# Cross-attention and experts: GpSimd's long operations in pieces, ScalarE normalises three batches, q is stacked by DMA

## The diff under test

For batches 1 to 3 ScalarE normalises x, as rstd * x + shift, with the shift from two small GpSimd operations more. For the same batches the place_q matmuls and their copies out of PSUM are gone: SyncE's queue copies the parts of q from q_hi and q_lo into q_st, by 12 DMAs of 32 rows and 2 KB each, and for batches 2 and 3 writes zeros first by 4 more. GpSimd splits the weights in 9 pieces each and adds bo in 4 per batch, in another order. TensorE waits for q_st_landed before the scores. All lists of steps are new; what follows are their beginnings, cut where a line is "...".

```diff
 PE_ORDER = """
-            v2@0 k0@1 k1@2 xt0@3 k2@4 k3@5 q0@3 v1@2 v3@4 v0@5 place_q0@3 place_q0@2 place_q0@4
-            sq0@3 place_q0@5 sq0@2 sq0@4 xt1@0 sq0@3 sq0@5 sq0@2 sq0@1 sq0@4 q1@0 sq0@5 sq0@2 sq0@3
-            sq0@1 sq0@4 sq0@5 place_q1@0 place_q1@2 sq0@3 sq0@1 place_q1@4 sq1@5 sq1@2 place_q1@3
...
+            v3@0 k0@1 xt0@2 k1@3 k2@4 k3@2 v1@1 q0@5 v0@1 xt1@3 v2@4 q1@3 place_q0@5 place_q0@1
+            place_q0@2 place_q0@5 sq0@1 sq0@3 sq0@2 xt2@4 sq0@1 sq0@5 sq0@3 sq0@2 sq0@4 q2@1 sq0@3
+            sq0@5 sq0@2 sq0@4 sq0@3 sq0@5 sq0@2 sq0@4 xt3@3 q3@3 max0@1 sq1@4 sq1@2 sq1@0 sq1@4
+            sq1@2 sq1@5 sq1@0 sq1@4 sq1@2 st0@1 st0@5 st0@0 sq1@4 sq1@1 st0@2 st0@5 sq1@4 st0@0
+            sq1@1 sq1@2 sq1@4 st0@5 st0@1 st0@0 st0@2 st0@4 st0@5 weigh0@1 weigh0 sq1@4 weigh0
+            max1@4 den0@1 sq2@3 sq2@5 sq2@2 inv0@1 sq2@0 st1@4 st1@3 st1@5 st1@2 st1@1 st1@0 st1@4
...
 DVE_ORDER = """
-            moments0 norm0 moments1 k0 k1 v2 k2 k3 v1 q0 v3 v0 norm1 sq0*9 q1 sq0*7 sq1*2 place_max0
-            sq1*14 moments2 place_max1 moments3 norm2 split_router0 norm3 den0 q2 q3 att0 wo0
...
+            moments0 norm0 moments1 k0 moments2 v1 k1 k2 k3 v0 q0 moments3 q1 v2 sq0*16 q2
+            place_max0 v3 split_router0 sq1*16 place_max1 q3 den0 sq2*4 att0 wo0 sq2*2 midnorm0 x2t0
...
 ACT_ORDER = """
-            ctx_rep1 ctx_rep2 ctx_rep0 ctx_rep3 k0 k1 xt0 k2 k3 q0 place_q0*4 xt1 q1 split_gate0
-            split_up0 place_q1*4 max0 st0*12 max1 xt2 den_copy0 st1 xt3 st1 q2 q3 inv0 st1*3
...
+            ctx_rep1 ctx_rep2 ctx_rep0 ctx_rep3 k0 xt0 k1 k2 k3 norm1 q0 xt1 norm2 q1 place_q0*4 xt2
+            split_up0 norm3 split_gate0 q2 xt3 max0 st0*12 q3 den_copy0 max1 inv0 st1*12 x2t0
...
 POOL_ORDER = """
-            place0 root0 place1 place2 place3 root1 k_bd1 k_bd2 k_bd0*4 k_bd1 x_bo1 x_bo0 k_bd1*2
-            k_bd3 k_bd2 k_bd3 k_bd2*2 split_gate0 split_up0 k_bd3*2 root2 root3 x_bo2 x_bo3 midroot0
-            midroot1 midroot2 midroot3
...
+            place0 root0 place1 place2 place3 root1 root2 k_bd2 x_bo1*2 k_bd0*4 root3 k_bd2 k_bd3
+            split_up0 k_bd3 k_bd1*3 x_bo1 x_bo2*3 k_bd1 x_bo2 k_bd3*2 x_bo0 split_up0*6 k_bd2*2
+            x_bo0*3 split_gate0*2 x_bo1 split_up0*2 x_bo3*2 split_gate0*7 x_bo3*2 midroot0 midroot1
+            midroot2 midroot3
...
-SP_ORDER = "put0 spread0*4 store0 put1 spread1*4 store1 put2 spread2*4 put3 spread3 store2 spread3*3 store3"
+SP_ORDER = "place1 place2 place3 put0 spread0*4 store0 put1 spread1*4 store1 put2 spread2*4 put3 spread3*2 store2 spread3*2 store3"
...
+        shifts = [b for kind, b, _, _ in POOL_PLAN if kind == "root" and ("norm", b, 0) in ACT_N]
+
         def normalised(b):
+            if ("norm", b, 0) in ACT_N:
+                return xn_by_act, ACT_N["norm", b, 0]
...
+            def place_q(b):
+                i = b % 2
+                if b >= 2:
+                    sp.wait_ge(st_ps, PE_N["st", b - 2, NJ * G - 1])
+                    for g in range(G):
+                        sp.dma_start(q_st[QUAD * g:QUAD * (g + 1), i, g].bitcast(F32), zeros[:])\
+                            .then_inc(q_st_landed[i][g], 16)
+                for ready, n, src, parts in ((q_hi_ready, ACT_N["q", b, 0], q_hi, (0, 2)),
+                                             (q_lo_ready, DVE_N["q", b, 0], q_lo, (1,))):
+                    sp.wait_ge(ready, n)
+                    for g in range(G):
+                        for part in parts:
+                            a = quads(g)[part]
+                            sp.dma_start(q_st[QUAD * a:QUAD * (a + 1), i, g].bitcast(F32),
+                                         src[QUAD * g:QUAD * (g + 1), i].bitcast(F32))\
+                                .then_inc(q_st_landed[i][g], 16)
...
+                if which == 0 and ("norm", b, 0) in ACT_N:
+                    nc.gpsimd.tensor_scalar(minus_mean[:, b], mean_var[:, 0, b, :, 0], -1.0, None, ALU.mult)\
+                        .then_inc(mean_ready, 1)
+                    pool.wait_ge(mean_ready, shifts.index(b) + 1)
                 pool.wait_ge(var_ready[which], POOL_N[("root", "midroot")[which], b, 0])
                 nc.gpsimd.tensor_tensor(rstd[:, which, b], var_eps[:, which, b], minus_half[:], ALU.pow)\
                     .then_inc(rstd_ready[which], 1)
+                if which == 0 and ("norm", b, 0) in ACT_N:
+                    pool.wait_ge(rstd_ready[0], POOL_N["root", b, 0])
+                    nc.gpsimd.tensor_tensor(shift[:, b], minus_mean[:, b], rstd[:, 0, b], ALU.mult)\
+                        .then_inc(shift_ready, 1)
...
+            nc.gpsimd.memset(zeros[:], 0.0).then_inc(zeros_ready, 1)
+            nc.gpsimd.memset(q_st[:, 1].bitcast(F32), 0.0).then_inc(zeros_ready, 1)
+            pool.wait_ge(zeros_ready, 2)
...
-                    nc.gpsimd.tensor_tensor(x_sb[:, b], x_sb[:, b], bo_sb[:].unsqueeze(1).to_broadcast([P, T, D]),
-                                            ALU.add).then_inc(x_bo_ready, 1)
+                    nc.gpsimd.tensor_tensor(x_sb[:, b, part], x_sb[:, b, part], bo_sb[:], ALU.add)\
+                        .then_inc(x_bo_ready, 1)
                 elif kind == "split_gate":
                     pool.wait_ge(gate_hi_ready, 1)
-                    nc.gpsimd.tensor_tensor(wg_lo[:], wg_f, wg_hi[:].bitcast(F32), ALU.subtract)\
+                    nc.gpsimd.tensor_tensor(wg_lo[:, part], wg_f[:, part], wg_hi[:, part].bitcast(F32), ALU.subtract)\
                         .then_inc(gate_lo_ready, 1)
                 elif kind == "split_up":
                     pool.wait_ge(up_hi_ready, 1)
-                    nc.gpsimd.tensor_tensor(wu_lo[:], wu_f, wu_hi[:].bitcast(F32), ALU.subtract)\
+                    nc.gpsimd.tensor_tensor(wu_lo[:, part], wu_f[:, part], wu_hi[:, part].bitcast(F32), ALU.subtract)\
                         .then_inc(up_lo_ready, 1)
...
+                elif kind == "norm":
+
+                    act.wait_ge(shift_ready, shifts.index(b) + 1)
+                    if b > 0:
+                        act.wait_ge(xt_ps, PE_N["xt", b - 1, 0])
+                    for t in range(T):
+                        ins = nc.scalar.activation(xn[:, 0, t], x_sb[:, b, t], ACT.Identity,
+                                                   bias=shift[:, b, t:t + 1], scale=rstd[:, 0, b, t:t + 1])
+                    ins.then_inc(xn_by_act, 1)
...
-                        pe.wait_ge(q_placed, ACT_N["place_q", b, g])
+                        if b >= 1:
+                            pe.wait_ge(q_st_landed[b % 2][g], {1: 48, 2: 64, 3: 112}[b])
+                        else:
+                            pe.wait_ge(q_placed, ACT_N["place_q", b, g])
                         pe.wait_ge(k_bd_ready, POOL_N["k_bd", b, g])
...
-                    pe.wait_ge(gate_lo_ready, 1)
+                    if b == 0:
+                        pe.wait_ge(gate_lo_ready, POOL_N["split_gate", 0, part])
...
-                    pe.wait_ge(up_lo_ready, 1)
+                    if b == 0:
+                        pe.wait_ge(up_lo_ready, POOL_N["split_up", 0, part])
```

More of the change, by code:

```diff
@@ L20 @@
 PE_ORDER = """
-            v2@0 k0@1 k1@2 xt0@3 k2@4 k3@5 q0@3 v1@2 v3@4 v0@5 place_q0@3 place_q0@2 place_q0@4
-            sq0@3 place_q0@5 sq0@2 sq0@4 xt1@0 sq0@3 sq0@5 sq0@2 sq0@1 sq0@4 q1@0 sq0@5 sq0@2 sq0@3
-            sq0@1 sq0@4 sq0@5 place_q1@0 place_q1@2 sq0@3 sq0@1 place_q1@4 sq1@5 sq1@2 place_q1@3
-            sq1@4 sq1@3 sq1@2 max0@5 sq1@4 sq1@1 sq1@0 sq1@3 sq1@2 sq1@4 sq1@1 sq1@0 sq1@3 sq1@2
-            st0@5 st0@4 st0@1 sq1@0 st0@5 st0@3 st0@4 st0@2 st0@1 st0@0 weigh0@5 st0@2 st0@1 st0@4
@@ new lines @@
+            place_q0@2 place_q0@5 sq0@1 sq0@3 sq0@2 xt2@4 sq0@1 sq0@5 sq0@3 sq0@2 sq0@4 q2@1 sq0@3
[3 more added lines that the diff above has]
+            max1@4 den0@1 sq2@3 sq2@5 sq2@2 inv0@1 sq2@0 st1@4 st1@3 st1@5 st1@2 st1@1 st1@0 st1@4
+            wo0@3 st1@5 weigh1@2 sq2@5 sq2@4 st1@3 st1@0 st1@1 st1@5 weigh1 x2t0@5 weigh1 router0@5
@@ new lines @@
+            gate0@1 den1@2 up0@0 sq2@3 sq2@4 gate0@5 sq2@3 sq2@4 up0@1 down0 gate0@3 sq2@4 sq2@2
+            up0@0 comb0@3 gate0@5 sq3@4 sq2@1 up0@3 sq2@5 sq2@2 gate0@4 sq2@1 sq3@5 up0@0 sq3@4
+            sq3@5 gate0@3 sq3@1 sq3@2 up0@4 sq3@3 max2@5 gate0@1 inv1@2 up0@3 down0 gate0@0 st2@4
+            up0@2 down0 wo1@0 down0 st2@3 st2@4 st2@1 st2@5 down0 st2@4 st2@0 st2@2 st2@1 st2@5
+            st2@3 weigh2@4 down0 x2t1@2 down0 weigh2 down0 router1@2 st2@3 gate0@5 sq3@1 sq3@0 up0@3
+            weigh2 gate1@0 sq3@3 down0 den2@4 comb1@5 up1@3 sq3@0 sq3@1 gate1@2 sq3@4 sq3@5 up1@0
@@ new lines @@
+            sq3@4 sq3@2 gate1@1 down1 up1@4 inv2@2 gate1@0 max3@4 up1@2 wo2@0 down1 gate1@2 st3@4
+            up1@1 st3@2 st3@3 gate1@0 st3@5 down1 st3@2 up1@4 st3@5 gate1@3 down1 weigh3@2 down1
+            x2t2@5 down1 up1@4 st3@3 gate1@0 router2@5 up1@4 down1 gate1@3 st3@1 up1@5 st3@4 gate2@0
+            down1 up2@1 weigh3 gate2@5 st3@0 up2@3 st3@5 gate2@1 st3@4 up2@3 down1 weigh3 down2
```

(48 more changed lines are left out.)

## The computation

```python
x = x + attention(layernorm(x), ctx)       # softmax(q k^T / sqrt(8)) v, then wo, bo
n = layernorm(x)
scores, idx = top_k(n @ router_w.T + router_bias, 2)
combine = softmax(scores) scattered to 16 columns
routed = sum_e combine[:, e] * ((silu(n @ gate[e]) * (n @ up[e])) @ down[e])
x = x + routed + (silu(n @ sh_gate.T) * (n @ sh_up.T)) @ sh_down.T
```

## The kernel as it stood

| what | value |
|---|---|
| measured time, median of 3 runs (lowest, highest) | 189.18 us (187.73, 189.28) |
| profiled execution, its own time | 188.48 us |
| its span in the trace | 186.6 us |
| busy TensorE, VectorE, ScalarE, GpSimd | 175.4, 127.3, 101.1, 35.1 us |
| idle of TensorE in 20 to 30 us, in 30 to 110 us | 4.70 us, 0.18 us |
| VectorE busy in 10 to 20 us, in 20 to 30 us | 9.78 us, 9.59 us |
| granted clock of TensorE, 10 to 20, 20 to 30, 30 to 40, from 40 us | 1.00, 0.88, 0.78, 1.00 |

### One profiled run, no edit

One profiled execution on the slowest core, in us unless ns is written; L12 is line 12 of the kernel. 1 busy time (PEld: TensorE's weight loads), 2 busy tenths in 40 slices (PEclk: granted clock), 3 DMA queues, 4 the chain that ended last, 5 costly groups with the idle time before them and its releaser, 6 DMA issues.

```text
span 186.6 us, 3261 instructions
## 1 busy us (share of the span) xinstructions
PE 175.4 (94%) x1064; PEld 129.9 (70%) x1064; DVE 127.3 (68%) x374; ACT 101.1 (54%) x168; POOL 35.1 (19%) x57
## 2 busy tenths in 40 slices
PE   7999918999999999999999999999999989998993
PEld 7876508544647578898845789885667779886863
DVE  3599999943644869988361999844516799853563
ACT  2445915897959953268929231895954237312120
POOL 3798993252020000020000002000000300000000
PEclk9999995899999999999999999999999999999999
DMA  6996000000000005910010690000010791049701
GB/s 161 263 223 157 5 0 0 0 0 2 4 0 0 0 11 189 235 31 0 11 45 11 203 227 20 2 5 0 4 56 7 216 206 31 2 129 217 167 4 56
DMA packets 16144, 13.52 MB, mean 72 GB/s; under 512 B 5488, under 2 KB 11856, under 8 KB 16128
## 3 DMA queue, kind: packets, MB, share of 16 engines
q1 hardware_dynamic: 15472, 12.76, 27.3%
q10 hardware_dynamic: 656, 0.56, 1.1%
HBM read 12.13 MB, written 1.18 MB: 71 GB/s over the span
## 4 chain that ended last, share of the span: by engine, by line
PE 75%; DVE 11%; DMA 7%; SPq 2%; issue 1%; ACTq 1%; POOLq 1%; POOL 0%; ACT 0%; DVEq 0%
PE bank L887 14%; PE bank L822 12%; PE bank L743 8%; PE bank L806 7%; PE bank L744 7%; PE bank L745 7%; PE bank L739 5%; DMA spread<-weights 5%; PE bank L793 4%; DVE neg_max L637 4%; DMA wv_sb<-in_wv 2%; PE bank L838 2%; SPq L379 2%; PE bank L776 1%; DVE max_st L649 1%; DVE xn L564 1%
## 5 line engine op out<-in xcount | busy, mean ns | idle before, releaser
L537 ACT ACTIVATE silu<-bank 128x512 f32<-128x512 f32 x36 | 21.5, 598 | 41.2 <-PE bank L745 40.7
L887 PEld LDWEIGHTS bank<-wd_sb,hid 128*128 128x128 f32 x288 | 37.0, 191 | 5.4 <-DVE hid L718 2.1
L887 PE MATMUL bank<-wd_sb,hid 128*128 128x128 f32 x288 | 37.9, 276 | 1.3 <-DVE hid L718 1.3
L703 DVE TENSOR_TENSOR hid_u<-bank,silu 128x512 f32<-128x512 f32 (+1 forms) x33 | 22.0, 668 | 13.4 <-PE bank L745 11.8
L499 ACT ACTIVATE probs<-bank 102x512 f32<-102x512 f32 (+1 forms) x48 | 25.1, 608 | 9.1 <-PE bank L806 7.5
L637 DVE TENSOR_REDUCE neg_max<-bank 128x4 f32<-128x308 f32 x64 | 26.2, 467 | 5.5 <-PE bank L793 5.4
L718 DVE TENSOR_TENSOR hid<-spread,hid_u 128x512 f32<-128x512 f32 (+1 forms) x33 | 21.6, 667 | 4.8 <-DMA spread<-weights 3.4
L402 POOL TENSOR_SCALAR var_eps<-mean_var 128x4 f32<-128x4 f32 x8 | 2.3, 291 | 106.8 <-DVE mean_var L556 106.7
L793 PE MATMUL bank<-k_bd,q_st 128*128 128x308 f32 x64 | 17.5, 366 | 0.5 <-ACT q_st L454 0.5
L743 PE MATMUL bank<-x2t_hi,wg_hi 128*128 128x512 f32 x36 | 16.7, 463 | 0.1
L743 PE MATMUL bank<-x2t_hi,wu_hi 128*128 128x512 f32 x36 | 16.5, 458 | 0.0
(11 more groups left out here) (95 smaller groups left out, 275.4 us busy)
## 6 DMA issues: line engine op xcount, KB each, us to landing
spread<-weights SPq DMA_DIRECT2D x8, 512.0 KB, 7.5
spread<-weights SPq DMA_DIRECT2D x16, 128.0 KB, 2.9
spread<-weights SPq DMA_DIRECT2D x8, 256.0 KB, 4.1
x_sb<-in_x SPq DMA_DIRECT2D x3, 256.0 KB, 5.1
out_y<-x_sb SPq DMA_DIRECT2D x3, 256.0 KB, 2.3
hid<-in_gate SPq DMA_DIRECT2D x1, 512.0 KB, 5.3
hid_u<-in_up SPq DMA_DIRECT2D x1, 512.0 KB, 4.4
wd_sb<-in_down SPq DMA_DIRECT2D x1, 512.0 KB, 4.2
```

Source lines behind the costliest of these rows:

```text
L537: nc.scalar.activation(silu[:, u % NS], bank("gate", b, part)[:], ACT.Silu).then_inc(silu_done, 1)
L703: nc.vector.tensor_tensor(hid_u[:, u % NS, tok], bank("up", b, part + 1)[:, tok], silu[:, u % NS, tok], ALU.mult).then_inc(hid_u_done, 1)
L887: ins = nc.tensor.matmul(acc_of(b, t)[:, t * D:(t + 1) * D], hid[:, u % NS, t * P:(t + 1) * P], wd_sb[:, part], start=(part == 0 and first ...
```

## A guess before measuring

TensorE was taken to bound the kernel from the scores on, VectorE to set the pace between 11 and 28.5 us; 2.5 + 3.7 + 2.7 + 1 - 2 = 8 us of 189.2 gave 181 us, range 177 to 185.5.

## Timing with the edit

Run time went down by 1.2%.

| | before | changed |
|---|---|---|
| median of 20 runs each | 188.35 us | 186.38 us |
| lowest and highest | 186.91, 191.39 us | 183.98, 189.49 us |
| ratio to before, 95% interval | | 0.9884 (0.9854 to 0.9914) |
| profiled execution, span | 188.48, 186.6 us | 186.80, 184.9 us |
| busy TensorE, VectorE, ScalarE, GpSimd | 175.4, 127.3, 101.1, 35.1 us | 172.4, 122.9, 107.8, 42.3 us |

What follows compares the result with a forecast made beforehand.

Steps and rivals of the forecast that it cites:

- the wait for batch 2's q copies: Before batch 2's scores: SyncE issues 16 copies in about 10 us where the order leaves some 8; 2 us lost.
- the gain of the early gap: Ahead of batch 0's maxima: shorter GpSimd holds on VectorE start their transposes at about 26, not 28.6 us; 2.5 us gained.
- The 1.5 us set against it: Before batch 0's maxima: 1.5 us taken back for VectorE's added moments and q, and ScalarE's normalising delaying the first q.
- 1 us of clock: Around the wait before the transposes of batch 0's maxima: the shorter gap may spare 1 us of low clock.
- 3.7 us of placing: Behind the first maxima: TensorE is spared 16 matmuls placing batches 2 and 3, 0.23 us apart; 3.7 us gained.
- 2.7 us of projections and transposes: Batches 2 and 3: projections, 1.80 us, and eight transposes, 0.87 us, move into the early gaps; 2.7 us gained.
- Behind comb of batch 3 nothing changes: From comb of batch 3 to the end: nothing changes, so the tail moves along; no term in the sum.

## Review

### Why the prediction was wrong

Forecast were 181 us, 8 us less; measured were 186.38 us against 188.35, a ratio of 0.9884 (0.9854 to 0.9914). **The main cause: the 5.8 us of TensorE work that the change spares behind the first maxima came back as waits and low clock, 7.0 us in the traces, and the largest of these is the wait for batch 2's q copies with the half clock behind it. With a third operand buffer, so that these copies don't wait, the changed kernel takes 0.9735 of the time before (0.9668 to 0.9802), some 2.8 us less than without it. What remains is about the gain of the early gap: with only the long GpSimd operations cut in pieces, the kernel before takes 0.9770 of its time (0.9712 to 0.9828), less than with the whole change and not to be told from the change with the third buffer.**

- **That the transposes of the first maxima start at about 26 instead of 28.6 us was right.** They started at 25.75 us: the two small VectorE operations ahead of them took 0.35 and 0.41 us instead of 2.30 and 2.56. The 1.5 us set against it for VectorE's added work were nearer 0.6, as the kernel before reached this point at 25.13 us once the long operations were moved away. The gap was even worth more than the 2.5 us and 1 us of clock that I gave it: the pieces alone saved 4.3 us, the operations moved later and left whole 3.5 us (0.9811, 0.9755 to 0.9868), since the half clock of before (0.50 from 28 to 34 us) went with it in both. The Trainium skill, "SBUF — State Buffer", section "Who interferes with whom", says that VectorE in its two-port modes and GpSimd lock each other out for a whole instruction. The trace of before agrees: the first cast ended 0.04 us behind GpSimd's instruction of 2.62 us.
- **That TensorE is spared 3.7 us of placing and 2.7 us of projections and transposes behind that point was nearly right as work and wrong as time.** Counted by steps its work behind the first maxima fell by 5.8 us, not 6.4, because five more scores of batch 1 now stand behind that point. I took every one of them off the end. From the first maxima to batch 0's wo TensorE had 2.4 us less to do and took 3.0 us longer, 23.3 against 20.3 us.
- **The wait for batch 2's copies was foreseen and sized too small, 2 us with 1 us of clock gained beside it where it cost 3.7 us; this is the largest single term that failed.** The issues took 10.0 us as forecast, and the order left 7.9 us, so TensorE waited 1.70 us idle. But only that was priced. The score matmuls behind the wait came 0.6 us apart, the pace of the issues, and the granted clock was 0.50 from 44 to 48 us: the clock's loss was moved, not saved. With the third buffer, so without the wait, this stretch took 3.7 us less (19.65 against 23.33 us), and the timed kernel 2.8 us less.
- **The same stretch, first maxima to batch 0's wo, had other losses that the sum puts at nothing.** Even with the third buffer it has 5.1 us beyond its work, 2.9 more than in the kernel before with the pieces alone. The placing of batch 1's maxima was held: one cast took 1.62 us until GpSimd's last piece was through. With GpSimd kept off it took 0.20 us, and the stretch 0.64 us less. Where the other 2.2 us lie can be read from the traces, but no run tested it. TensorE waited 0.78 us for VectorE's copy of batch 0's inverse denominators, a wait that the pieces alone don't have. And from the first maxima to the first weighing it took 8.1 us against 5.9 with the pieces alone, for about 1 us more of work: four more scores and two more transposed scores stand in it, with VectorE's maxima without a gap beside them (fifteen in 6.39 us).
- **"Behind comb of batch 3 nothing changes" was wrong.** From the combine transposes of batch 2 on there were 8.5 us beyond the work instead of 6.8; TensorE's down matmuls waited 3.1 us for the weighted hidden values, against 1.3 us before. From the combine transposes of batch 3 alone to the end it was 27.0 against 25.4 us: the new order puts three down steps of batch 2 there instead of two, 0.9 us of work. So the store of batch 2's output comes 6.1 us behind these transposes instead of 4.7, and spreads of batch 3's weights wait behind it in SyncE's queue, the last four of eight (the last six in the kernel before). With all eight issued ahead of that store, on top of the third buffer, the stretch was 25.7 instead of 27.4 us in the traces, but the timed runs don't show the gain (0.9766 against 0.9735).

In sum: 2.9 us gained up to the first maxima, 5.8 us of work spared behind it, 5.3 and 1.7 us lost again make 1.7 us, which is what the spans show (186.6 and 184.9). The forecast had 2.5 us gained, 6.4 us spared, 1 us lost and nothing lost at these four places.

### What to carry to other kernels

Work taken off the busiest engine is worth its time only where nothing new ends later: look up in the order which step first needs what the new path delivers, and price the wait with the clock that falls behind it, since here a wait of 1.7 us idle cost 3.7 us of its stretch. Where a queue issues one transfer in 0.63 us, sixteen in a row are a 10 us operation; start them from a buffer that is free early. Test the parts of a bundle alone: here the simplest part was worth more than the whole, and the other parts, even with their largest wait taken away, added nothing that the runs resolve.

### What the runs showed of the hardware

- A row of short GpSimd operations doesn't always let VectorE in between them. In the kernel with the pieces alone a 64-column cast took 0.24 us in the middle of nine pieces; in the changed kernel the same kind of cast, for batch 1's maxima, took 1.66 us at 38.48 us, while some four pieces of 0.4 us went by, and ended 0.05 us behind the last. By the Trainium skill, "SBUF — State Buffer", section "Who interferes with whom", the lock is for one instruction, and the cast would come through behind the piece that runs, 0.4 us, if its turn came then; here the measurement decides, and what tells the two cases apart isn't shown.
- The half clock moves with the gap. Before it followed 3.94 us without a matmul; in the changed kernel it followed 1.70 us of idle time with a few matmuls around it. It lasted from 27.6 to 34.5 us before and from 43.1 to 49.9 us in the changed kernel, by stretches of 1 us some 6.8 us in both. At the start of two other executions it followed a wait for a weight's transfer, of 1.85 us (0.50 from 8 to 11 us) and of 1.65 us (0.50 from 9 to 12 us); behind waits of 1.51 and 1.09 us at the same place the clock stayed at 1.00.
